# An expert tile's transposes placed inside the next tile's wide products, expert numbers packed four to a load, and row loads issued one unit earlier

## The edit

On TensorE, a tile's wide product is issued in two halves of three matmuls, and the transposes of the tile before stand between them. The low part of the rows is used last, and waited for just before its first use. ScalarE's and VectorE's orders are turned to match. Four expert numbers are packed as base-8 digits in one integer, so that TensorE loads from memory once in four tiles and takes each number out with register arithmetic. `load_h` (and in the first stage `store_acc` with it) moves from unit 1 to unit 0; in the last stage it then waits for `acc_ok` and no longer stands behind `own_ok`.

```diff
-    def tile_hidden(pe, i, unit):
-        pe.wait_ge(xhi_ok, i + 1)
-        pe.wait_ge(xlo_ok, i + 1)
-        ...
-        mm = [(z_, w_, f) for z_, w_ in ((zhi, whi), (zlo, whi), (zhi, wlo)) for f in range(FT)]
-        for n, (z_, w_, f) in enumerate(mm):
+    def tile_hidden(pe, i, unit, halves=(0, 1)):
+        mm = [(n, z_, w_, f) for n, (z_, w_, f) in
+              enumerate((z_, w_, f) for z_, w_ in ((zhi, whi), (zhi, wlo), (zlo, whi)) for f in range(FT))]
+        if 0 in halves:
+            pe.wait_ge(xhi_ok, i + 1)
+            ...
+        for n, z_, w_, f in mm[3 * halves[0]:3 * halves[-1] + 3]:
+            if n == 4:
+                pe.wait_ge(xlo_ok, i + 1)
...
-            unit_of = lambda i: pe.value_load(units[0:1, i:i + 1], min_val=NS, max_val=NU - 1)
+            def unit_of(i, code):
+                if i % PACK == 0:
+                    code = pe.value_load(units[0:1, i // PACK:i // PACK + 1], min_val=0, max_val=NE ** PACK - 1)
+                unit[i] = (code // NE ** (i % PACK)) % NE + NS
+                return code
...
             for i in range(NT):
+                tile_hidden(pe, i, unit[i], (0,))
+                if i >= 1:
+                    tile_back(pe, i - 1)
+                tile_hidden(pe, i, unit[i], (1,))
                 if i < NT - 1:
-                    unit[i + 1] = unit_of(i + 1)
+                    code = unit_of(i + 1, code)
                     tile_turn(pe, i + 1)
                 ...
                 if i >= 2:
                     tile_output(pe, i - 2, unit.pop(i - 2))
-                if i >= 1:
-                    tile_back(pe, i - 1)
-                tile_hidden(pe, i, unit[i])
...
# ScalarE, images 0 to 21
-                    if u == 1 and k > 0:
+                    if u == 0 and k > 0:
                         store_acc(act, k - 1)
                         load_h(act, k + 1)
...
# ScalarE, expert tiles
             for i in range(NT):
+                if i >= 1:
+                    tile_head(act, i - 1)
+                tile_silu(act, i)
                 if i < NT - 1:
                     tile_high(act, i + 1)
                 ...
                 if i >= 2:
                     evict(act, i - 2)
-                if i >= 1:
-                    tile_head(act, i - 1)
-                tile_silu(act, i)
...
# ScalarE, images 22 to 32
+                    if u == 0 and XN < k < K - 1:
+                        act.wait_ge(acc_ok, k)
+                        load_h(act, k + 1)
                     if u == 1 and k > XN:
                         act.wait_ge(own_ok, k - XN)
                         act.dma_start(out[k - 1, 1:N, :]...)
-                        if k < K - 1:
-                            load_h(act, k + 1)
...
# VectorE, expert tiles
             for i in range(NT):
+                if i >= 1:
+                    tile_split(dve, i - 1)
+                tile_product(dve, i)
                 if i < NT - 1:
                     tile_low(dve, i + 1)
                 ...
-                if i >= 1:
-                    tile_split(dve, i - 1)
-                tile_product(dve, i)
```

More of the change, by code:

```diff
@@ L1129, in stage_b @@
     first8 = sb("first8", [P, NE])
-    units = sb("units", [1, NT], I32)
+    PACK = 4
+    units = sb("units", [1, NT // PACK], I32)
     te = raws[0:1, 4 * WIDE:4 * WIDE + NT]
@@ L1296, in tile_turn @@
         last.then_inc(xt_ps, 1)
-    def tile_hidden(pe, i, unit):
-        pe.wait_ge(xhi_ok, i + 1)
-        pe.wait_ge(xlo_ok, i + 1)
[L1301 to L1304, removed]
-        mm = [(z_, w_, f) for z_, w_ in ((zhi, whi), (zlo, whi), (zhi, wlo)) for f in range(FT)]
-        for n, (z_, w_, f) in enumerate(mm):
+    def tile_hidden(pe, i, unit, halves=(0, 1)):
[3 more added lines that the diff above has]
+            pe.wait_ge(xhi_ok, i + 1)
+            if i < 2:
+                pe.wait_ge(uu_ok, XN * NS - 1)
+            else:
+                pe.wait_ge(xu_ok, i - 1)
+        for n, z_, w_, f in mm[3 * halves[0]:3 * halves[-1] + 3]:
+            if n == 4:
+                pe.wait_ge(xlo_ok, i + 1)
             w = w_[:, bass.ds(unit, 1), f * 2 * UH:(f + 1) * 2 * UH].rearrange("p u n -> p (u n)")
             last = pe.matmul(ps[:, i % 2, 0:2 * UH], z_[i % 2][:, 0, f * P:(f + 1) * P], w, start=(n == 0), stop=(n == len(mm) - 1))
-        last.then_inc(x12_ps, 1)
+        if 1 in halves:
+            last.then_inc(x12_ps, 1)
     def tile_back(pe, i):
@@ L1557, in _ @@
             pe.wait_ge(unit_ok, 1)
-            unit_of = lambda i: pe.value_load(units[0:1, i:i + 1], min_val=NS, max_val=NU - 1)
-            unit = {0: unit_of(0)}
+            unit, code = {}, None
+            def unit_of(i, code):
[3 more added lines that the diff above has]
+                return code
+            code = unit_of(0, code)
             tile_turn(pe, 0)
             for i in range(NT):
+                tile_hidden(pe, i, unit[i], (0,))
+                if i >= 1:
+                    tile_back(pe, i - 1)
+                tile_hidden(pe, i, unit[i], (1,))
                 if i < NT - 1:
-                    unit[i + 1] = unit_of(i + 1)
+                    code = unit_of(i + 1, code)
                     tile_turn(pe, i + 1)
@@ L1769, in lists @@
             def lists():
-                chain(dve.memset(te, float(NS)))
+                chain(dve.memset(te, 0.0))
                 for e in range(NE - 1):
@@ L1773, in lists @@
                                                    op0=ALU.is_ge, op1=ALU.add))
-                dve.tensor_copy(units[:], te).then_inc(unit_ok, 1)
+                by_load = te.rearrange("p (n j) -> p n j", j=PACK)
+                for j in range(PACK - 2, -1, -1):
+                    chain(dve.scalar_tensor_tensor(out=by_load[:, :, j], in0=by_load[:, :, j + 1], scalar=float(NE),
+                                                   in1=by_load[:, :, j], op0=ALU.mult, op1=ALU.add))
+                dve.tensor_copy(units[:], by_load[:, :, 0]).then_inc(unit_ok, 1)
             def route(k, u):
```

## The computation

```python
xf = layernorm(h).reshape(-1, 256)                     # 32 * 257 rows
shared = silu(xf @ shared_w1.T) * (xf @ shared_w2.T) @ shared_w3.T      # hidden width 1024
scores = sigmoid(xf @ router_w.T)                      # 8 experts
_, top_idx = top_k(scores + expert_bias, 2)
gates = scores * one_hot(top_idx).sum(-2)
h1, h2 = split(einsum('td,ehd->teh', xf, w12), 2)      # 256 wide for each expert
routed = einsum('teh,edh->td', silu(h1) * h2 * gates, w3)
h = h + shared + routed
```

## The kernel as it stood

| what | value |
|---|---|
| median of 3 runs | 2484.83 us |
| the profiled execution: its time, its span | 2481.5 us, 2478.9 us |
| TensorE matmul busy, whole span | 2255.8 us (91%) |
| from 1900 to 2300 us, nearly all expert tiles: TensorE, VectorE, ScalarE busy | 395.84, 173.24, 195.30 of 400 us |
| granted TensorE clock there | 1.00 |
| from 2340 to 2479 us, last shared stage: TensorE, VectorE, ScalarE busy | 127.22, 89.18, 38.01 of 139 us |
| there, VectorE's `z` L1169 waits for the transfer of `hb` | 16.0 us in 6 waits |
| from 1130 to 1860 us, the same wait | 28.6 us in 17 waits |

### Profiler output for the unedited kernel

One profiled execution on the slowest core, in us unless ns is written; L12 is line 12 of the kernel. 1 busy time (PEld: TensorE's weight loads), 2 busy tenths in 40 slices (PEclk: granted clock), 3 DMA queues, 4 the chain that ended last, 5 costly groups with the idle time before them and its releaser, 6 DMA issues. The chain is left out here.

```text
span 2478.9 us, 42448 instructions
## 1 busy us (share of the span) xinstructions
PE 2255.8 (91%) x15647; PEld 1885.7 (76%) x15647; DVE 1410.5 (57%) x3027; ACT 1006.0 (41%) x2074; POOL 691.9 (28%) x735
## 2 busy tenths in 40 slices
PE   3789999999999999999987599999999999999998
PEld 2567777677777776777754599989998888888998
DVE  6356666666666666666651344476664444444666
ACT  0134544445444454444443333322224555553222
POOL 3322323323223232232210311100003333333665
PEclk9699999999999999999995699999999999999999
DMA  2243332422323424334130433200003333333554
GB/s 76 34 70 58 62 73 49 77 64 56 73 55 71 72 48 77 56 65 73 39 62 10 142 136 120 90 27 27 27 27 88 94 94 95 96 96 109 172 163 138
DMA packets 125336, 189.42 MB, mean 76 GB/s; under 512 B 23153, under 2 KB 76418, under 8 KB 125138
## 3 DMA queue, kind: packets, MB, share of 16 engines
q1 hardware_dynamic: 102050, 135.52, 23.6%
q0 software_dynamic: 12736, 34.69, 5.6%
q10 hardware_dynamic: 10352, 16.52, 2.0%
HBM read 84.52 MB, written 49.58 MB: 54 GB/s over the span
## 5 line engine op out<-in xcount | busy, mean ns | idle before, releaser
L791 DVE TENSOR_REDUCE mx<-ps 128x2 f32<-128x514 f32 x512 | 350.8, 685 | 213.7 <-PE ps L447 213.7
L631 ACT ACTIVATE pT<-ps 128x514 f32<-128x514 f32 x512 | 307.6, 601 | 377.5 <-PE ps L464 373.9
L447 PE MATMUL ps<-km,q 112*128 112x258 f32 x1024 | 263.7, 339 | 90.9 <-DVE mx L791 78.6
L447 PEld LDWEIGHTS ps<-km,q 112*128 112x128 f32 x1024 | 162.4, 191 | 187.8 <-DVE mx L791 139.7
L1905 POOL DMA_INDIRECT z<-zd,itab x136 | 129.0, 948 | 516.0 <-DVE itab L1821 268.7
L464 PE MATMUL ps<-q,km 114*128 114x258 f32 x1024 | 234.0, 311 | 12.4 <-ACT pT L631 8.9
L1213 PE MATMUL ps<-zhi,whi 128*128 128x256 f32 x1056 | 217.9, 288 | 5.6 <-POOL wlo L1924 5.6
L1213 PE MATMUL ps<-zhi,wlo 128*128 128x256 f32 x1056 | 214.2, 284 | 0.0
L1213 PE MATMUL ps<-zlo,whi 128*128 128x256 f32 x1056 | 213.7, 284 | 0.0
L464 PEld LDWEIGHTS ps<-q,km 114*128 114x128 f32 x1024 | 165.1, 196 | 61.8 <-issue 31.5
L1241 ACT ACTIVATE sil<-ps 128x512 f32<-128x512 f32 x132 | 78.9, 598 | 258.5 <-PE ps L1213 258.0
(11 more groups left out here) (309 smaller groups left out, 4980.9 us busy)
## 6 DMA issues: line engine op xcount, KB each, us to landing
yd<-raws SPq DMA_DIRECT2D x136, 128.0 KB, 2.4
q<-qhi SPq DMA_DIRECT2D x128, 129.0 KB, 4.2
km<-khi SPq DMA_DIRECT2D x256, 64.5 KB, 3.3
xs<-in_x SPq DMA_DIRECT2D x64, 256.0 KB, 4.6
z<-hscr SPq DMA_DIRECT2D x46, 256.0 KB, 2.8
raws<-in_wu SPq DMA_DIRECT2D x12, 768.0 KB, 4.6
hscr<-h SPq DMA_DIRECT2D x34, 256.0 KB, 5.1
zd<-z SPq DMA_DIRECT2D x33, 256.0 KB, 2.0
```

The source lines that it names most:

```text
L447: last = pe.matmul(ps[:, k, 0:NP], q2[p % U][0:MAXROW, QAT[g], t * P:(t + 1) * P], km[p % 2][0:MAXROW, k, g, :], start=True, stop=True)
L631: act.activation(pT[:, 2 * g:2 * g + 2, t, :], ps[:, 4:6, 0:N], ACT.Exp, scale=HD ** -0.5).then_inc(s_ok, 1)
L791: dve.tensor_reduce(mx[:, t, 2 * QAT[g]:2 * QAT[g] + 2], ps[:, 0:2, 0:N], AX_X, ALU.max, negate=True).then_inc(mx_ok, 1)
```

## Timing with the edit

New time over old: 0.9929, so faster.

The changed kernel takes 2468.93 us, the median of ten runs (2460.02 to 2475.13), against 2485.22 us for the kernel before (ten runs, 2482.02 to 2490.37). The ratio is 0.9929, with a 95% interval of 0.9912 to 0.9947: about 17 us, or 0.7%, faster. The forecast of 2456 us (2440 to 2473) holds the time by luck: 29 us were forecast, 26 of them in the expert tiles, and the tiles gave nothing, while the row loads, priced at 3 us, gave the whole 17 us.

What follows compares the result with a forecast made beforehand. TensorE was taken to set the pace in the expert stage, at 2.80 us a tile with a stall. From 2485 us, 26 us for the tiles and 3 us net for the row loads came off: 2456 us, range 2440 to 2473 us.

Steps and rivals of the forecast that it cites:

- The row loads: priced at 3 us net: Both shared stages: loading the next image's rows earlier gains 3 us net, after a possible delay on ScalarE.
- the earlier row loads spare at most TensorE's waits for `z`, 4.8 us: Last shared stage: the upper limit set on what the earlier row loads could gain, 4.8 us.
- The feared cost of the earlier load: Unit 0: ScalarE stops until the image before is summed, perhaps delaying the next SiLU some tenths of a microsecond an image.
- The expert tiles: 26 us forecast: Expert stage: without TensorE's stall a tile takes about 2.61 us, 0.19 us less, or 26 us over 136 tiles.
- the packed expert numbers take loads off a queue that shows no gap at that place, so I give them nothing: TensorE's queue in the expert tiles: packing the expert numbers spares loads but was given no gain.
- just in time: Head of the expert tile: ScalarE finishes the high part at 2103.00, so a little gain may be lost; no size given.
- the two transposes inside the product: Expert tile: the transposes moved into the wide product come back there at an estimated 0.15 to 0.20 us.
- the wide product could start 0.37 us earlier: Expert tile: without the stall the wide product starts at 2103.07 and not 2103.44, 0.37 us earlier.
- The rival: Expert tiles: TensorE's instruction queue binds, an assumed 0.1 us more a tile, 2496 us; slower by over 0.2% had chance 0.07.

## Afterwards

### Why the prediction held the time and missed the place

**The main cause of the 17 us** is the earlier load of the next image's rows. With the row loads moved up alone the kernel took 2463.59 us against 2486.16 us (ratio 0.991, 0.9887 to 0.9934). With everything but the row loads changed it took 2486.96 us (ratio 1.0003, 0.9985 to 1.002). In the last shared stage VectorE had waited for the rows about 2.8 us in an image, 24.7 us in all. A load takes 2.6 to 7.4 us from its issue to its landing (median 2.9), and in unit 1 it was issued too close to its use, in the last stage behind the sum of the image before and the routed rows as well. The time fell inside the forecast range by luck: a gain of 26 us that did not come and a gain of 14 us more than was forecast offset each other.

**The row loads: priced at 3 us net, measured at the whole 17 us.** The step that failed is the bound "the earlier row loads spare at most TensorE's waits for `z`, 4.8 us". It counted one of TensorE's waits, over part of the last stage, and put the first shared stage, where the same load moves, at nothing. When VectorE stood still for 2.8 us, what came next in its timeline was late too: the routed rows' sums, the next unit's product and its low part. TensorE met the same delay again under other names: as the wait for the low part `hlo`, the high part `hhi`, and "issue". Together the idle time before its weight loads fell from 18.4 to 5.4 us in that stage, 13.0 us, and the part of the stage behind the tiles' last output product shrank by 14.8 us (213.1 to 198.3). A few images of the first shared stage gave 4.8 us more. The chain of waits of the kernel before pointed there: from 2340 to 2360 us, the row load is 18.4% of the chain, its largest item. VectorE's waits for the rows, 28.6 us from 1130 to 1860 us and 16.0 us from 2340 us on, were known ahead and not followed. They would not have given the size either: an image of the last stage had the row load on the chain for 3.7 us and VectorE waiting for 2.8 us, and gained 1.5 us (19.04 to 17.53). In the first stage 15.5 us of VectorE's waits, in eight images from 1695 to 1860 us, were worth less than 1 us: the images there follow one another every 21.3 us before and every 21.2 us after.

**The feared cost of the earlier load did not show.** ScalarE now waits in unit 0 for the sum of the image before. In the last stage TensorE's waits for low parts fell from 12 (6.2 us) to 3 (3.5 us), and those for high parts stayed at 3 (4.3 and 4.0 us).

**The expert tiles: 26 us forecast, nothing measured.** The step that failed is "the packed expert numbers take loads off a queue that shows no gap at that place, so I give them nothing". The loads they spare were free indeed, as far as the runs show. What they add is register arithmetic, and it stands where it is dearest: at the first use of the number, behind the wait for the high part of the rows and ahead of the first weight load of the wide product. One tile shows it: ScalarE finished the high part at 2104.07, the arithmetic started at 2104.10 and took 157 ns, and the weight load started at 2104.31. With one load for each tile in place of four to a load, the arithmetic is the 46 ns that the address alone takes, two tiles are 2.713 us apart and not 2.798, and the kernel took 2455.47 us. Worked out from the trace of the changed kernel, the length of the arithmetic goes with the place in the pack (medians 110, 119, 150 and 157 ns for the four places), and the distance from the tile before goes with it, 2.776, 2.784, 2.815 and 2.822 us. Its mean of 133 ns exceeds 46 ns by 87 ns, and a tile is 85 ns longer.

The Trainium skill, on its page Perfetto Trace Analysis, section "Per-instruction lifecycle: what the profiler-reported window actually captures", says that an instruction of the sequencer alone waits for its semaphores before it executes, and that the profile shows only the execution. The trace agrees: the arithmetic appears 0.03 us after the high part ends, and the wait ahead of it is in no row.

**The rest of the forecast gain.** The order alone gave 0.083 us a tile and not 0.19. Two terms were too kind. The high part was called "just in time", so that a little might be lost, and no sum was put to it: without the packing, the wide product's weight load still came at 2104.62, where the pace of the output product (0.24 us after 2104.32) would have let it start at 2104.56, so 0.06 us of stall is left. And the two transposes inside the product were put at 0.15 to 0.20 us: there the wide product with them takes 1.73 us (2104.63 to 2106.36), and before the change without them it took 1.51 us (2103.44 to 2104.95), so they cost 0.22 us. They had cost 0.20 us outside it (2103.24 to 2103.44): nothing is hidden by placing them inside. The forecast took it that the wide product could start 0.37 us earlier; 0.37 - 0.06 - 0.22 is 0.09 us. That split is read from one tile and was not tried on its own.

**The rival had the right engine and the wrong size.** The strongest way to the other side was TensorE's instruction queue, with register arithmetic in it, at 0.1 us over today's 2.80 us. It was the queue that ate the gain, yet by its position behind a wait. It was not short of time as a whole: with one load for each tile it did 0.45 us of loading and preparing per tile, and the kernel was the fastest of all.

What stays open: whether the packed numbers would cost nothing if the arithmetic stood ahead of the wait. A run that asked for the unpacked number ahead of the next tile's transposes left the arithmetic where it was (2464.15 us, with the same 46 to 167 ns in front of the wide product), and shows nothing on it.

### What to carry to other kernels

When an engine in the middle of the chain waits for a transfer, add up the idle time of the engine that sets the pace in that stage, under every name. Here one wait that named the delayed value said 4.8 us, all the idle time before TensorE's weight loads said 18.4 us, and 14.8 us were gained. The wait of the engine in the middle is no price: 24.7 us of it gave 14.8 us in one stage, and 15.5 us of it gave less than 1 us in another.

In these runs work on registers was free where its queue was ahead, and cost its full length behind the last semaphore before the array's next instruction. Saving loads that no stall shows, in exchange for arithmetic at the point of use, can undo a better order; look at the queue's own rows and not only at the engine's.

### What the runs showed of the hardware

- On TensorE's queue a load of one number from memory took 295 to 497 ns (medians 300 to 303 in three kernels) and its preparation 151 to 165 ns. An address from a ready number took 46 to 52 ns, with the division and the remainder in it 110 to 167 ns.
- The granted clock is not the same from run to run. Twelve executions of the changed kernel took 2460.0 to 2475.1 us with a mean granted clock of 0.969 to 0.961, and the slower ones had the lower clock. In the expert tiles it was 1.00 in the profiled executions before and after, so there the spread comes from elsewhere; no run shows what moves it.
- A transpose of 128 by 128 between two wide matmuls cost the array as much as between an output and a wide product, 0.10 to 0.11 us each, read from one tile of either kind.
